# A vision-transformer block on one core: half 0's context images and two normalizations placed earlier, the attended rows' centring folded into Wo

## The diff under test

The output projection's weights are multiplied once by the centring matrix (and so is the bias), and the centred attended rows are summed in PSUM from a product on the normalized tokens and one on the regrouped context; the VectorE addition and the separate centring product go, for both halves. Half 0's context images are transposed ahead of the scores in units 3 and 4. Its first variance stands ahead of unit 7's transposes, the second centring ahead of unit 7's contexts, and the second variance right behind them; these use banks of their own, so for half 0 VectorE reads the centred rows out of PSUM and the copy of them goes. Four fillers are left out, and others are smaller or in another bank.

```diff
--- before.py
+++ after.py
@@ -65,8 +65,8 @@
...
 WARM_ROUTE = (3, 1, 1)
-WARM_TAIL = (1, 2)
-WARM_UNIT = (64, 128)
+WARM_TAIL = 2
+WARM_UNIT = 64
 POOL_EXPERTS = ((2, 5), ())
...
@@ -219,9 +220,9 @@
...
         s_ctxT, s_ctxc, s_ctxf = sem("s_ctxT"), sem("s_ctxc"), [sem("s_ctxf0"), sem("s_ctxf1")]
-        s_o_mm, s_y, s_z, s_h2, s_zf, s_flat = sem("s_o_mm"), sem("s_y"), sem("s_z"), sem("s_h2"), sem("s_zf"), sem("s_flat")
-
-        s_cgamma = sem("s_cgamma")
+        s_z, s_h2, s_zf, s_flat = sem("s_z"), sem("s_h2"), sem("s_zf"), sem("s_flat")
+
+        s_cgamma, s_cwo_mm, s_cwo = sem("s_cgamma"), sem("s_cwo_mm"), sem("s_cwo")
         s_wtop, s_part = sem("s_wtop"), [sem("s_part0"), sem("s_part1")]
...
@@ -256,6 +257,15 @@
...
         NORM_BANK = 7
+
+        def att_bank(h):
+            return NORM_BANK
+
+        def hid_bank(h):
+            return (2, NORM_BANK)[h]
+
+        def ln_var_bank(use, h):
+            return ((0, 3)[use - 1], NORM_BANK)[h]
 
...
@@ -427,10 +437,19 @@
...
 
-            def norm_square(use, h, b):
-                act.wait_ge(s_cen[use], h + 1)
-                nc.scalar.activation(sq[:, use, h], bank(b, HT), ACT.Square).then_inc(s_sq[use], 1)
-                nc.scalar.copy(xc[:, use, h], bank(b, HT)).then_inc(s_xc[use], 1)
+            def attended_square(h):
+                act.wait_ge(s_cen[1], h + 1)
+                act.wait_ge(s_cwo, 2)
+                nc.scalar.activation(sq[:, 1, h], bank(att_bank(h), HT), ACT.Square, bias=cbo[:]).then_inc(s_sq[1], 1)
+                if h == 1:
+                    nc.scalar.activation(xc[:, 1, h], bank(att_bank(h), HT), ACT.Identity,
+                                         bias=cbo[:]).then_inc(s_xc[1], 1)
+
+            def hidden_square(h):
+                act.wait_ge(s_cen[2], h + 1)
+                nc.scalar.activation(sq[:, 2, h], bank(hid_bank(h), HT), ACT.Square).then_inc(s_sq[2], 1)
+                if h == 1:
+                    nc.scalar.copy(xc[:, 2, h], bank(hid_bank(h), HT)).then_inc(s_xc[2], 1)
 
...
@@ -482,12 +501,17 @@
...
             keys_of(act, 0, 3, nc.scalar.copy, s_lk, slice(SPLIT, TOKENS))
+            act.wait_ge(s_cwo_mm, 1)
+            nc.scalar.copy(cwo[:], bank(NORM_BANK, EMB)).then_inc(s_cwo, 1)
+            nc.scalar.copy(cbo[:], PS[:, NORM_BANK, EMB:EMB + 1]).then_inc(s_cwo, 1)
             unit_exp(0)
...
             for n in range(ALL_UNITS):
+                if n == 7:
+                    norm_rstd(1, 0, ln_var_bank(1, 0))
                 act.wait_ge(s_pT, n + 1)
...
@@ -497,19 +521,19 @@
...
                     values(1, 1)
-                if n == 6:
-                    norm_square(1, 0, NORM_BANK)
+                if n == 3:
+                    context_out(0, 0)
                 if n == 4:
                     context_out(0, 1)
+                if n == 6:
+                    attended_square(0)
                 if n + 2 < ALL_UNITS:
...
                     values(1, 0)
-                if n == 3:
-                    context_out(0, 0)
-            norm_rstd(1, 0, NORM_BANK)
+            hidden_square(0)
+            norm_rstd(2, 0, ln_var_bank(2, 0), 1.0 + EPS)
             context_out(1, 0)
-            norm_square(2, 0, NORM_BANK)
             context_out(1, 1)
...
@@ -544,7 +568,6 @@
...
 
-            norm_rstd(2, 0, NORM_BANK, 1.0 + EPS)
             pair_exp(0, 0)
...
@@ -554,12 +577,12 @@
...
             route_out(0)
-            norm_square(1, 1, NORM_BANK)
-            norm_rstd(1, 1, NORM_BANK)
+            attended_square(1)
+            norm_rstd(1, 1, ln_var_bank(1, 1))
             pair_sigmoid(0, 3)
             broadcast_out(0, POOL_EXPERTS[0][0])
-            norm_square(2, 1, NORM_BANK)
-            norm_rstd(2, 1, NORM_BANK, 1.0 + EPS)
+            hidden_square(1)
+            norm_rstd(2, 1, ln_var_bank(2, 1), 1.0 + EPS)
             broadcast_out(0, POOL_EXPERTS[0][1])
...
@@ -693,15 +716,14 @@
...
 
-            def residual(h):
-                dve.wait_ge(s_o_mm, h + 1)
-                nc.vector.scalar_tensor_tensor(out=y[:, h], in0=bank(NORM_BANK, HT), scalar=cols_s[:, C_BO:C_BO + 1],
-                                               in1=n1[:, h], op0=ALU.add, op1=ALU.add).then_inc(s_y, 1)
-
             def attended_rows(h):
                 dve.wait_ge(s_rstd[1], h + 1)
-                dve.wait_ge(s_xc[1], h + 1)
-                nc.vector.tensor_tensor(z[:, h], xc[:, 1, h], rstd[:, 1, h], ALU.mult).then_inc(s_z, 1)
+                if h == 0:
+                    nc.vector.scalar_tensor_tensor(out=z[:, h], in0=bank(att_bank(h), HT), scalar=cbo[:],
+                                                   in1=rstd[:, 1, h], op0=ALU.add, op1=ALU.mult).then_inc(s_z, 1)
+                else:
+                    dve.wait_ge(s_xc[1], 1)
+                    nc.vector.tensor_tensor(z[:, h], xc[:, 1, h], rstd[:, 1, h], ALU.mult).then_inc(s_z, 1)
 
...
@@ -712,8 +734,10 @@
...
                 dve.wait_ge(s_rstd[2], h + 1)
-                dve.wait_ge(s_xc[2], h + 1)
-                nc.vector.tensor_tensor(zf[:, h], xc[:, 2, h], rstd[:, 2, h], ALU.mult).then_inc(s_zf, 1)
+                if h == 1:
+                    dve.wait_ge(s_xc[2], 1)
+                centred = (bank(hid_bank(0), HT), xc[:, 2, 1])[h]
+                nc.vector.tensor_tensor(zf[:, h], centred, rstd[:, 2, h], ALU.mult).then_inc(s_zf, 1)
                 dve.wait_ge(s_zf, h + 1)
...
@@ -854,13 +878,11 @@
...
                     softmax_shift(n + 2)
-                if n == 6:
-                    residual(0)
                 if n == 7:
                     attended_rows(0)
+                    hidden_rows(0)
                 context_norm(n)
 
-            hidden_rows(0)
             flat_rows(0)
...
@@ -981,13 +1002,11 @@
...
 
-            def norm_center(use, h, b, rows):
-                mm(bank(b, HT), center, rows, start=True, stop=True).then_inc(s_cen[use], 1)
-
-            def norm_var(use, h, b):
+            def norm_var(use, h):
                 pe.wait_ge(s_sq[use], h + 1)
-                pe.wait_ge(s_xc[use], h + 1)
-                mm(bank(b, HT), mean, sq[:, use, h], start=True, stop=True).then_inc(s_var[use], 1)
+                if h == 1:
+                    pe.wait_ge(s_xc[use], 1)
+                mm(bank(ln_var_bank(use, h), HT), mean, sq[:, use, h], start=True, stop=True).then_inc(s_var[use], 1)
 
...
@@ -1089,39 +1108,44 @@
                                                ident[0:TOKENS, 0:TOKENS])
                 last.then_inc(s_ctxT, 1)
 
-            keep_warm(WARM_REGROUP)
+            mm(bank(NORM_BANK, EMB), wqkvo_s[:, 3], center, start=True, stop=True)
+            mm(PS[:, NORM_BANK, EMB:EMB + 1], center, cols_s[:, C_BO:C_BO + 1], start=True, stop=True).then_inc(s_cwo_mm, 1)
+            keep_warm(WARM_REGROUP, 6)
             unit_scores(0)
             pe.wait_ge(s_qk, 4)
             unit_scores(1)
-            keep_warm(WARM_KEYS)
+            keep_warm(WARM_KEYS, 6)
             values(0, 0)
             pe.wait_ge(s_v, 2)
             values(0, 1)
 
-            def attend_out(h):
-                pe.wait_ge(s_ctxf[h], 16 * HI)
+            def attend_residual(h):
                 if h == 0:
                     pe.wait_ge(s_ctxc, 2)
                 else:
                     pe.wait_ge(s_route_step, 1)
-                mm(bank(NORM_BANK, HT), wqkvo_s[:, 3], ctx_f[:, h].rearrange("p i t -> p (i t)"), start=True,
-                   stop=True).then_inc(s_o_mm, 1)
-
-            def center_attended(h):
-                pe.wait_ge(s_y, h + 1)
-                norm_center(1, h, NORM_BANK, y[:, h])
+                mm(bank(att_bank(h), HT), center, n1[:, h], start=True, stop=False)
+
+            def attend_out(h):
+                pe.wait_ge(s_cwo, 2)
+                pe.wait_ge(s_ctxf[h], 16 * HI)
+                mm(bank(att_bank(h), HT), cwo[:], ctx_f[:, h].rearrange("p i t -> p (i t)"), start=False,
+                   stop=True).then_inc(s_cen[1], 1)
 
             def center_hidden(h):
 
                 pe.wait_ge(s_XB, h + 1)
                 pe.wait_ge(s_XBc, 1)
                 pe.wait_ge(s_cgamma, 1)
-                pe.wait_ge(s_lnv[1], h + 1)
-                mm(bank(NORM_BANK, HT), center, XB[:, h], start=True, stop=False)
                 if h == 0:
-                    keep_warm(1, 0)
+                    pe.wait_ge(s_sub, ALL_UNITS)
+                else:
+                    pe.wait_ge(s_lnv[1], 2)
+                mm(bank(hid_bank(h), HT), center, XB[:, h], start=True, stop=False)
+                if h == 0:
+                    keep_warm(1, 1)
                 pe.wait_ge(s_z, h + 1)
-                mm(bank(NORM_BANK, HT), center_gamma[:], z[:, h], start=False, stop=True).then_inc(s_cen[2], 1)
+                mm(bank(hid_bank(h), HT), center_gamma[:], z[:, h], start=False, stop=True).then_inc(s_cen[2], 1)
 
             def gate_logits(h):
                 pe.wait_ge(s_flat, h + 1)
@@ -1189,35 +1213,33 @@
 
 
```

(44 more changed lines are left out.)

## The computation

```python
def _L0_attn_ref(x, Wq, bq, Wk, bk, Wv, bv, Wo, bo, gamma, beta):
    ...
    context = context.reshape(B, L, D)
    out = context @ Wo.T + bo
    out = out + x
    mu = jnp.mean(out, axis=-1, keepdims=True)
    var = jnp.mean(jnp.square(out - mu), axis=-1, keepdims=True)
    out = (out - mu) / jnp.sqrt(var + LN_EPS) * gamma + beta
    return out
...
h = h + _L0_attn_ref(_layernorm(h), ...)
h = h + _L0_ffn_ref(_layernorm(h), ...)   # layernorm again inside, router, 8 experts, top 2
```

## The kernel as it stood

| | |
|---|---|
| time, median of 3 runs | 95.71 us (95.65 to 96.25) |
| profiled execution | 95.81 us, span 94.0 us |
| PE (TensorE matmul) busy | 83.8 us (89%) |
| DVE (VectorE) busy | 57.1 us (61%) |
| ACT (ScalarE) busy | 46.3 us (49%) |
| POOL (GpSimd) busy | 16.9 us (18%) |
| chain that ended last, by engine | PE 67%, DVE 17%, ACT 7%, issue 5% |
| granted TensorE clock | full in every slice |
| fillers (keep_warm, line 941) | 18.1 us busy, 62 matmuls |

### Its profile

The page is one execution under the profiler, slowest core; times in us unless marked ns, Lnnn a source line. Parts: engine busy times, 40 slices in busy tenths (PEclk is TensorE's granted clock), DMA queues, the critical chain, the costliest instruction groups (busy, mean ns, idle before and its releaser), DMA issues.

```text
span 94.0 us, 1565 instructions
## 1 busy us (share of the span) xinstructions
PE 83.8 (89%) x544; PEld 64.7 (69%) x544; DVE 57.1 (61%) x165; ACT 46.3 (49%) x100; POOL 16.9 (18%) x20
## 2 busy tenths in 40 slices
PE   5998999979979999999999869977996998899980
PEld 4765668557748988798789458736874875577750
DVE  3956232348747755577315069985937799699710
ACT  5633669588097365672375807476461262640000
POOL 7700590005089500000000000000505000000000
PEclk9999999999999999999999999999999999999999
DMA  0889960350540000002000020000000000000101
GB/s 22 248 231 335 395 289 0 79 91 0 123 54 0 0 3 7 0 1 55 4 7 0 3 53 0 0 0 0 0 7 0 0 0 0 3 0 0 57 0 57
DMA packets 4407, 5.00 MB, mean 53 GB/s; under 512 B 1648, under 2 KB 3504, under 8 KB 4272
## 3 DMA queue, kind: packets, MB, share of 16 engines
q1 hardware_dynamic: 4400, 4.91, 17.9%
HBM read 3.57 MB, written 0.27 MB: 41 GB/s over the span
## 4 chain that ended last, share of the span: by engine, by line
PE 67%; DVE 17%; ACT 7%; issue 5%; DVEq 0%; ACTq 0%
PE PS L1186 11%; PE PS L941 10%; PE PS L1063 8%; PE PS L1042 7%; PE PS L1052 4%; PE PS L999 3%; PE PS L961 3%; PE PS L990 2%; PE PS L1139 2%; ACT lnv L437 2%; PE PS L1149 2%; ACT rstd L440 2%; DVE flat L718 2%; PE PS L994 2%; PE PS L1174 1%
## 5 line engine op out<-in xcount | busy, mean ns | idle before, releaser
L941 PE MATMUL PS<-zeros 128*128 128x256 f32 (+2 forms) x62 | 18.1, 404 | 1.2 <-DVE zeros L587 1.2
L941 PEld LDWEIGHTS PS<-zeros 128*128 128x128 f32 x62 | 12.2, 213 | 2.8 <-DVE zeros L587 1.2
L1186 PE MATMUL PS<-hsc,weo_s 128*128 128x260 f32 x56 | 14.1, 384 | 0.0
L1186 PEld LDWEIGHTS PS<-hsc,weo_s 128*128 128x128 f32 x56 | 9.9, 190 | 2.5 <-DVE hsc L842 0.4
L842 DVE TENSOR_TENSOR hsc<-hid,PS 128x520 f32<-128x520 f32 x14 | 9.5, 691 | 2.5 <-PE PS L1174 1.5
L676 DVE TENSOR_REDUCE mx<-PS 65x8 f32<-65x520 f32 x8 | 5.6, 694 | 6.9 <-PE PS L1042 6.9
L396 POOL TENSOR_TENSOR hsp<-hid,cb_s 128x520 f32<-128x520 f32 x2 | 2.6, 1284 | 37.7 <-ACT cb_s L545 37.7
L478 ACT ACTIVATE prob<-prob 65x520 f32<-65x520 f32 x8 | 5.1, 637 | 8.6 <-DVE prob L681 8.6
L1063 PEld LDWEIGHTS PS<-v,probT 65*65 65x65 f32 x128 | 8.4, 139 | 0.9 <-ACT probT L494 0.8
L1063 PE MATMUL PS<-v,probT 65*65 65x17 f32 x128 | 8.6, 210 | 0.0
L1139 PE MATMUL PS<-flat,win_s 128*128 128x260 f32 x32 | 8.3, 393 | 0.3 <-DVE hid L827 0.3
(11 more groups left out here) (140 smaller groups left out, 142.3 us busy)
## 6 DMA issues: line engine op xcount, KB each, us to landing
weo_s<-weo SPq DMA_DIRECT2D x1, 1024.0 KB, 7.6
qkv_c<-qkv_f SPq DMA_DIRECT2D x8, 97.5 KB, 3.5
wtok_s<-wtok SPq DMA_DIRECT2D x2, 256.0 KB, 4.1
x_s<-patches SPq DMA_DIRECT2D x2, 256.0 KB, 4.4
win_s<-win SPq DMA_DIRECT2D x1, 512.0 KB, 5.8
ctx_f<-ctx_c SPq DMA_DIRECT2D x8, 32.5 KB, 2.1
out<-o_s SPq DMA_DIRECT2D x2, 130.0 KB, 1.8
wqkvo_s<-wqkvo SPq DMA_DIRECT2D x1, 256.0 KB, 5.2
```

The lines of the kernel that those rows point to most:

```text
L941: mm(bank(b, n), zeros[:, 0:EMB], zeros[:, 0:n], start=True, stop=True)
L1186: last = mm(bank(y_bank(h), HT), weo_s[:, e, k], src[:, k], start=False, stop=(e == EXPERTS - 1 and k == NK - 1))
```

## On the chip

Run time went down by 1.3%.

The changed kernel takes 94.72 us (median of 4 runs, 94.51 to 94.83) against 95.93 us for the kernel before (95.65 to 96.25); the ratio is 0.9867, 95% interval 0.9828 to 0.9906. That is 1.2 us or 1.3% faster; 93.7 had been forecast, counted from 95.7 us before, and the measured time lies inside the stated range, 0.2 us from its upper end.

What follows compares the result with a forecast made beforehand. TensorE was taken to bound the attention units, then half 0's second normalization, with the router on VectorE following. 95.7 us less 2.2 (earlier router) plus 0.2 (router-stage loss) gave 93.7 us, range 92.7 to 94.9.

Steps and rivals of the forecast that it cites:

- the gap of 2.5 us between the last contexts and the second variance closes: Half 0's second normalization: its variance product moves directly behind the last contexts, so the 2.5 us between them goes.
- the folding costs 0.35 us ahead of the first scores: Ahead of the first scores on TensorE: one 128-column product (0.22 us) and a one-column product, about 0.35 us together.
- the last contexts keep their end near 49.8 us: Last attention unit: smaller fillers and y's separate centring give up about the time the first normalization spends ahead of the contexts.
- not 2.2: Router start: about 2.2 us earlier, from the closed 2.5 us gap against about 0.35 us for folding Wo.
- in the router stage the saved addition and centring against a stall at half 1's output product: Router stage: VectorE addition (0.41 us) and centring (0.71 us) go, TensorE stalls at half 1's output product; 0.2 us net loss.
- the 0.8 allowed for: Half 1's output product: TensorE comes 2 us sooner and should stall up to 0.8 us for the context transfers.
- 0.5 or more had been credited: Router stage: dropping the VectorE addition and the centring ahead of the route transposes could give 0.5 us or more.
- everything behind shifts whole: After the router stage: the work behind hangs on this chain and shifts whole, with no gain or loss of its own.
- Faster by over 1%: Whole kernel: the outcome of a time more than 1% below the kernel before, given a chance of 0.85.

## Review

### Why the prediction was right in kind and too large

The main cause of the gain: half 0's second variance product, which heads the way to the router, stood behind two sets of context images, two centring products and fillers, 2.49 us after the last unit's contexts ended (49.77 to 52.26 us). It now follows them at once. With it put back behind the context images alone, it started 1.1 us later and the kernel's ratio to before went from 0.987 (0.983 to 0.991) back to 0.996 (0.993 to 0.999). The folding of Wo alone (the centring multiplied into the output weights), with all orders as before, took 0.5 us off (ratio 0.9945, interval 0.9902 to 0.9987; its trace has 0.2 us). So most of the 1.2 us is the place of this product. What the four fillers that were left out are worth by themselves no run shows; together with the folding and the other moves they are worth the 0.4% (0.1 to 0.7%) that stays when this product is put back.

- Forecast: the gap of 2.5 us between the last contexts and the second variance closes. Right: the contexts end and the variance starts at 50.79 us.
- Forecast: the folding costs 0.35 us ahead of the first scores. About right: its products take 0.22 and 0.12 us; from the start of half 1's projections to unit 0's transposes the time went from 6.39 to 6.64 us, 0.25 us.
- Forecast: the last contexts keep their end near 49.8 us, since the fillers and the centring given up pay for the first normalization in front of them. **This step failed**: they end at 50.79. Counted from the first unit's transposes they start 0.85 us later than before (22.71 against 21.86). Up to the start of unit 6's contexts nothing is lost or gained (18.81 against 18.80 us): of the filler given up ahead of them (0.49 us) the new residual product took 0.44, what was left went into a wait for ScalarE's copy of the probabilities, and behind that wait they take 1.12 in place of 0.91 us. From their end to the last contexts' start it is then 2.78 us where it was 2.15. What was weighed there was TensorE's share; what counts is the dependent chain, variance 0.55, logarithm 0.49, root 0.43, rows 0.50, gamma product 0.70 us and the hand-overs, for which TensorE waits. TensorE's own products in that stretch would take about 2.4 us, an estimate from these traces' 0.55, 0.47 (transposes), 0.49 (centring), 0.43 (filler) and 0.44 us (gamma product without a wait), so about 0.2 of the 0.63 us is more work and 0.4 is the wait. This is read from the trace; the one run that was to test it (the last contexts ahead of the centring) had the low clock and doesn't decide it. So the router started 1.6 us earlier and not 2.2. This is the larger part of the miss.
- Forecast: in the router stage the saved addition and centring against a stall at half 1's output product, 0.2 us lost net. Right in mechanism, too small: the stage from gate logits to half 1's first variance went from 9.20 to 9.63 us, a loss of 0.43. The stall itself was 0.37 us, less than the 0.8 allowed for; it would be gone had the transfers kept their date, but counted from the first unit's transposes they were issued 0.47 us later than before, their copies standing behind half 0's second logarithm and root on ScalarE. No run puts these copies first again. Behind the stall came three fillers of 1.29 us in all, as before, only then the fourth pair, and the third pair's result and the expert broadcasts hang on it. Without the three fillers the kernel took 94.12 us (ratio 0.9785, interval 0.9716 to 0.9853), with the output product behind the fourth pair its ratio was 0.9783; both intervals overlap the changed kernel's, and the traces carry the reading: from the first pair to half 1's first variance it was 8.42 and 8.57 us in place of 9.15. The forecast left out that fillers laid into a wait stay when that wait has moved ahead of them, and that the residual product is itself 0.44 us more on TensorE in this stage, which left the folding alone only 0.2 us there where 0.5 or more had been credited.
- Forecast: everything behind shifts whole. Right: 29.8 to 29.9 us from half 1's first variance to the end, in the kernel before, in the changed one and in every variant measured (the clock was full there).

Sum: 0.25 lost at the folding, 1.78 gained up to the gate logits, 0.43 lost in the router stage, gives 1.1 us, against 1.2 measured and 2.0 forecast. The stated range held because the misses were small, not because they cancelled: both large ones go the same way. "Faster by over 1%" came out at 1.3%, with 0.9 to 1.7% as the interval.

Transposing half 0's context images ahead of the scores brought nothing that can be measured: with them behind the scores again the ratio was 0.9861 (0.9796 to 0.9926), and unit 6's contexts started 18.85 us after the first unit in place of 18.81. The forecast gave them no term.

Left open: whether the last unit's contexts are better placed ahead of the second centring. The variant in which they were had the low clock in all its four runs, for 10 to 17 us (an estimate from mean granted clocks of 0.947 to 0.915), and took 101.8 us.

### What to carry to other kernels

When a chain that alternates between engines is put in front of other work on an in-order queue, price it by its length with all hand-overs, not by that engine's share of it. When a stage starts earlier, look at each transfer and each filler in it: a transfer doesn't come forward by itself (here it was issued 0.47 us later, since its copies fell behind the chain that was put first), and fillers sized for the old wait can become the new one (1.29 us here). A product that waits for a transfer belongs behind the work that needs none.

### What was not expected of the hardware

TensorE's granted clock has two levels in all these traces, 1.00 and 0.50. The Trainium skill ("TensorE: Matmul & The Clock Gate", section "What's actually happening") gives the same two levels, 1.2 and 2.4 GHz; the traces agree. In the variant with the last contexts first it fell in a stretch in which TensorE had been busy 2.00 of 2.00 and then 1.81 of 2.00 us, and stayed low from 48 to 64 us with TensorE between 1.43 and 2.00 of 2.00 us busy. It can differ between executions of one program: with the output product behind the fourth pair two of four had a mean clock of 0.947, with the context images behind the scores two of five, with the second variance behind the images two of ten 0.98. The kernel before, on the same two chips, had 0.997 to 1.000 in all 26 executions recorded beside these runs. What makes it fall no run here shows.

The last of half 1's context transfers landed 2.13 us after its issue, for 32.5 KB. The Trainium skill ("DMA: Bandwidth & Descriptors", section "Anatomy of one DMA — SWDGE (gpsimd) path") gives a fixed part of about 2.0 us for another way of issuing; this trace shows about the same for transfers that SyncE issues.
